# End stage of an attention and sign-weight layer: tiles turned by DMA instead of TensorE, half of the final add on GpSimd

## The edit

The eight TensorE transposes of a tile and ScalarE's copy of their result out of PSUM are gone. ScalarE issues one DMA that reads `xn2` in SBUF and writes it turned into `xn2T` in SBUF, which now has three buffers. VectorE adds only the left half of the product; ScalarE copies the right half out of PSUM into `ft`, and GpSimd adds it to `xt`, in turn with its adds of `b_out` for tiles 13 to 15. The store waits for both halves. The order of the sign passes around the first two tiles shifts accordingly.

```diff
@@ -135,7 +135,8 @@
     xt = [at(f"xt{i}", [128, D], F32, xt_home[i]) for i in range(NTO)]
     o_last = o_yr + 8192 * ((NB - 5) % YB)
     xn2 = [at(f"xn2{i}", [128, D], BF16, o_last + 2048 * i) for i in range(2)]
-    xn2T = [at(f"xn2T{i}", [128, D], BF16, o_last + 4096 + 2048 * i) for i in range(2)]
+    xn2T = [at(f"xn2T{i}", [128, D], BF16, o) for i, o in enumerate([o_last + 4096, o_last + 6144, o_sq + 2048])]
+    ft = [at(f"ft{i}", [128, 512], F32, o_k[1] + 2048 * i) for i in range(2)]
     bns2 = [at(f"bns2{i}", [128, 12], F32, o_sq + 1024 + 64 * i) for i in range(2)]
     mv2 = [at(f"mv2{i}", [128, 2], F32, o_sq + 1152 + 32 * i) for i in range(2)]
     rs2 = [at(f"rs2{i}", [128, 1], F32, o_sq + 1216 + 32 * i) for i in range(2)]
...
-    pT1 = [pA[0][:].bitcast(BF16), pA[1][:].bitcast(BF16)]
...
     s_xn2 = sem("xn2")
-    s_pt2 = sem("pt2")
-    s_x2t = sem("x2t")
+    s_x2t = [sem(f"x2t{i}") for i in range(3)]
     s_f = sem("ffn")
-    s_y = sem("y_done")
+    s_ft = sem("ffn_copied")
+    s_y = sem("y_left_done")
+    s_yr = sem("y_right_done")
@@ -317,7 +318,8 @@
         for t in range(NEARLY, NTO):
             sync.dma_start(out=xt[t][:], in_=x_h[t * 128:(t + 1) * 128, :]).then_inc(s_xt[t], 16)
         for t in range(NTO):
-            sync.wait_ge(s_y, 2 * t + 2)
+            sync.wait_ge(s_y, t + 1)
+            sync.wait_ge(s_yr, t + 1)
             sync.dma_start(out=y_h[t * 128:(t + 1) * 128, :], in_=xt[t][:]).then_inc(s_out, 16)
         sync.wait_ge(s_out, 16 * NTO)
 
@@ -533,28 +535,17 @@
                                       start=(p == first), stop=(p == NPAIR - 1))
             i.then_inc(s_o, 1)
 
-        def transpose_x(t):
-            tensor.wait_ge(s_xn2, t + 1)
-            if t < 2:
-                tensor.wait_ge(s_h, NACC - 1 + t)
-            if t >= 2:
-                tensor.wait_ge(s_x2t, t - 1)
-            for c in range(NCH):
-                i = tensor.transpose(pT1[t % 2][:, c * 128:(c + 1) * 128],
-                                     xn2[t % 2][:, c * 128:(c + 1) * 128], ident[:])
-            i.then_inc(s_pt2, 1)
-
         def ffn(t, half):
             if half == 0:
-                tensor.wait_ge(s_x2t, t + 1)
+                tensor.wait_ge(s_x2t[t % 3], 16 * (t // 3 + 1))
             if t == 0 and half == 0:
                 tensor.wait_ge(s_pe, 2 * NEARLY)
             if t >= 1:
-                tensor.wait_ge(s_y, 2 * t - 1 + half)
+                tensor.wait_ge(s_y if half == 0 else s_ft, t)
             for c in range(NCH):
                 if t == 0 and half == 0:
                     tensor.wait_ge(s_sg, c + 1)
-                i = tensor.matmul(ppb[half], xn2T[t % 2][:, c * 128:(c + 1) * 128],
+                i = tensor.matmul(ppb[half], xn2T[t % 3][:, c * 128:(c + 1) * 128],
                                   sgn[c][:, half * 512:(half + 1) * 512],
                                   start=(c == 0), stop=(c == NCH - 1))
             i.then_inc(s_f, 1)
@@ -595,17 +586,11 @@
                 weighted_v(late + 1, (0, 1), 0 if early or extra and 0 <= j < 60 else 4)
             if NB <= b < NB + 2:
                 out_proj(b - NB)
-            if b == NB + 2:
-                transpose_x(0)
 
         out_proj(2)
         for t in range(NTO):
             ffn(t, 0)
-            if 0 < t < NTO - 1:
-                transpose_x(t + 1)
             ffn(t, 1)
-            if t == 0:
-                transpose_x(1)
             if t + 3 < NTO:
                 out_proj(t + 3)
 
@@ -810,21 +795,18 @@
             vector.tensor_scalar(out=nm2[t % 2][:], in0=mv2[t % 2][:, 0:1], scalar1=-1.0, scalar2=None,
                                  op0=ALU.mult).then_inc(s_nm2, 1)
 
-        def add_ffn(t, half):
-            vector.wait_ge(s_f, 2 * t + half + 1)
+        def add_left(t):
+            vector.wait_ge(s_f, 2 * t + 1)
             vector.wait_ge(s_xn2, t + 1)
-            vector.tensor_tensor(out=xt[t][:, half * 512:(half + 1) * 512], in0=ppb[half],
-                                 in1=xt[t][:, half * 512:(half + 1) * 512], op=ALU.add).then_inc(s_y, 1)
+            vector.tensor_tensor(out=xt[t][:, 0:512], in0=ppb[0], in1=xt[t][:, 0:512], op=ALU.add).then_inc(s_y, 1)
 
         for t in range(NTO + 2):
             if t < NTO:
                 residual(t)
             if t >= 2:
-                add_ffn(t - 2, 0)
+                add_left(t - 2)
             if t < NTO:
                 stats(t)
-            if t >= 2:
-                add_ffn(t - 2, 1)
             if t == 1:
                 sums_turned(NACC - 1)
                 inverse_sums(NACC - 1)
@@ -930,27 +912,35 @@
             if t == 0:
                 scalar.wait_ge(s_av, NU - 8)
             if t >= 2:
-                scalar.wait_ge(s_pt2, t - 1)
+                scalar.wait_ge(s_x2t[(t - 2) % 3], 16 * ((t - 2) // 3 + 1))
             scalar.activation(out=xn2[t % 2][:], in_=xt[t][:], func=AF.Identity, bias=ns2[t % 2][:],
                               scale=rs2[t % 2][:]).then_inc(s_xn2, 1)
 
-        def copy_turned(t):
-            scalar.wait_ge(s_pt2, t + 1)
+        def turn(t):
+            scalar.wait_ge(s_xn2, t + 1)
+            if t >= 3:
+                scalar.wait_ge(s_f, 2 * t - 4)
+            scalar.dma_start(out=xn2T[t % 3][:].rearrange("p (c s) -> p c s", s=128), in_=xn2[t % 2][:],
+                             transpose=True).then_inc(s_x2t[t % 3], 16)
+
+        def copy_right(t):
+            scalar.wait_ge(s_f, 2 * t + 2)
             if t >= 2:
-                scalar.wait_ge(s_f, 2 * t - 2)
-            scalar.activation(out=xn2T[t % 2][:], in_=pT1[t % 2], func=AF.Copy).then_inc(s_x2t, 1)
+                scalar.wait_ge(s_yr, t - 1)
+            scalar.activation(out=ft[t % 2][:], in_=ppb[1], func=AF.Copy).then_inc(s_ft, 1)
 
         signs(0, 3)
         deviation(0)
-        signs(3, 6)
-        copy_turned(0)
-        signs(6, 7)
+        turn(0)
+        signs(3, 7)
         deviation(1)
+        turn(1)
         signs(7, 8)
-        copy_turned(1)
-        for t in range(2, NTO):
-            deviation(t)
-            copy_turned(t)
+        for t in range(2, NTO + 2):
+            if t < NTO:
+                deviation(t)
+                turn(t)
+            copy_right(t - 2)
 
     def gpsimd_prog(gpsimd):
         gpsimd.dma_start(out=Wkq[:], in_=wkq_h[0]).then_inc(s_wkq, 16)
@@ -1003,10 +993,21 @@
                 else:
                     gpsimd.dma_start(out=woutb[:], in_=wout_h).then_inc(s_wo, 16)
 
-        gpsimd.wait_ge(s_bo, 16)
-        for t in range(NEARLY, NTO):
+        def add_right(t):
+            gpsimd.wait_ge(s_ft, t + 1)
+            gpsimd.wait_ge(s_xn2, t + 1)
+            gpsimd.tensor_tensor(out=xt[t][:, 512:D], in0=ft[t % 2][:], in1=xt[t][:, 512:D],
+                                 op=ALU.add).then_inc(s_yr, 1)
+
+        def add_bout(t):
+            gpsimd.wait_ge(s_bo, 16)
             gpsimd.wait_ge(s_xt[t], 16)
             gpsimd.tensor_tensor(out=xt[t][:], in0=xt[t][:], in1=boutb[:], op=ALU.add).then_inc(s_xb, 1)
+
+        for t in range(NTO):
+            if t < NTO - NEARLY:
+                add_bout(NEARLY + t)
+            add_right(t)
 
     with es:
         with nc.Block() as block:
```

## What the kernel has to compute

```python
P = layernorm(x) @ W_in + b_in            # 16 heads x (Q, K, V, G) of 64
W = (EPS + cdist(Q, K)) ** -2
W = W / (EPS + sum(W, -1))
x = x + (G * (W @ V)) @ W_out + b_out
x = x + layernorm(x) @ sign(weight).T     # the end stage
```

## Where the time went without the edit

| | |
|---|---|
| time, median of 3 runs | 2067.06 us (2066.57 to 2068.28) |
| profiled execution: its own time, its span | 2067.18 us, 2065.6 us |
| cores | 2062.5 to 2065.6 us, granted clock 0.997 to 0.999 |
| 1985 to 2012 us: busy of 27 us | PE 26.0, DVE 22.85, ACT 16.2, POOL 2.6 |
| 2030 to 2052 us: busy of 22 us | PE 22.0, DVE 12.4, ACT 8.25, POOL 0 |
| VectorE half add of 128x512 (L816), mean | 0.692 us, x32 |
| ScalarE copy of the turned tile out of PSUM, 128x1024 (L941), mean | 1.024 us, x16 |
| TensorE turns, 128x128 each (L543) | x128, eight a tile |

### Its profile

The page is one execution under the profiler, slowest core; times in us unless marked ns, Lnnn a source line. Parts: engine busy times, 40 slices in busy tenths (PEclk is TensorE's granted clock), DMA queues, the critical chain, the costliest instruction groups (busy, mean ns, idle before and its releaser), DMA issues.

```text
span 2065.6 us, 27970 instructions; the slowest of 8 cores (2062.5 to 2065.6 us)
## 1 busy us (share of the span) xinstructions
PE 1700.2 (82%) x7284; PEld 596.6 (29%) x7284; DVE 1749.2 (85%) x2003; ACT 1967.4 (95%) x1705; POOL 1897.0 (92%) x578
## 2 busy tenths in 40 slices
PE   5978878888888878888888878888888878899888
PEld 2422232222322222222322232222322222222234
DVE  6878888888888888888888888888888888888886
ACT  3699999999999999999999999999999999999964
POOL 4389999999999999999999999999999999999930
PEclk9999999999999999999999999999999999999999
DMA  8600101001010101001010101001010004400022
GB/s 241 157 4 1 27 1 26 1 1 26 1 27 0 27 1 26 1 1 27 1 27 1 27 1 27 1 1 27 1 26 1 16 1 89 162 31 1 1 92 102
DMA packets 16453, 63.59 MB, mean 31 GB/s; under 512 B 3120, under 2 KB 3504, under 8 KB 15152
## 3 DMA queue, kind: packets, MB, share of 16 engines
q1 hardware_dynamic: 13088, 49.75, 8.2%
q0 software_dynamic: 3216, 12.06, 3.4%
HBM read 50.93 MB, written 8.39 MB: 29 GB/s over the span
## 4 chain that ended last, share of the span: by engine, by line
ACT 51%; issue 17%; DVE 16%; PE 13%; DMA 1%; ACTq 1%; DVEq 0%; SPq 0%
ACT yr L894 28%; ACT yr L900 23%; DVE yr L690 12%; PE pS L407 5%; PE pp L331 3%; PE pA L509 2%; PE pp L557 1%; DMA xst<-x 1%; PE pS L530 1%; DVE bns L674 1%; PE pS L380 1%; DVE bns L803 0%; ACTq L889 0%; ACT xn L934 0%; PE pA L348 0%
## 5 line engine op out<-in xcount | busy, mean ns | idle before, releaser
L986 POOL TENSOR_TENSOR wr<-yr 128x2048 bf16<-128x2048 f32 x512 | 1839.2, 3599 | 20.2 <-ACT yr L900 8.3
L690 DVE SCALAR_TENSOR_TENSOR yr<-yr,pS 128x1024 f32<-128x1024 f32 x1024 | 1204.1, 1216 | 250.7 <-ACT yr L894 243.8
L894 ACT ACTIVATE yr<-pS 128x1024 f32<-128x1024 f32 x1024 | 1029.5, 1091 | 5.1 <-PE pS L407 4.5
L900 ACT ACTIVATE yr<-yr 128x2048 f32<-128x2048 f32 x512 | 1014.2, 1981 | 0.0
L407 PE MATMUL pS<-Qh,Kh 68*128 68x512 bf16 x2048 | 607.4, 377 | 319.4 <-DVE yr L690 316.4
L509 PE MATMUL pA<-wr,Vs 128*128 128x512 bf16 x2048 | 695.1, 380 | 0.5 <-POOL wr L986 0.5
L407 PEld LDWEIGHTS pS<-Qh,Kh 68*128 68x128 bf16 x2048 | 134.4, 96 | 741.6 <-issue 733.9
L509 PEld LDWEIGHTS pA<-wr,Vs 128*128 128x128 bf16 x2048 | 186.2, 96 | 310.2 <-issue 113.0
L331 PE MATMUL pp<-XnT,Wvg 128*128 128x512 bf16 x768 | 222.4, 378 | 0.9 <-ACT Vs L863 0.9
L331 PE MATMUL pp<-XnT,Wkq 128*128 128x512 bf16 x768 | 211.5, 382 | 2.4 <-DVE sq L639 1.3
L331 PEld LDWEIGHTS pp<-XnT,Wkq 128*128 128x128 bf16 x768 | 73.1, 97 | 95.3 <-issue 26.4
(11 more groups left out here) (73 smaller groups left out, 796.6 us busy)
## 6 DMA issues: line engine op xcount, KB each, us to landing
xst<-x SPq DMA_DIRECT2D x32, 512.0 KB, 5.6
xt<-x SPq DMA_DIRECT2D x16, 512.0 KB, 15.0
y<-xt SPq DMA_DIRECT2D x16, 512.0 KB, 2.6
Kh<-st SPq DMA_DIRECT2D x14, 512.0 KB
Wkq<-w_kq POOLq DMA_DIRECT2D x8, 512.0 KB, 5.6
Wvg<-w_vg POOLq DMA_DIRECT2D x8, 512.0 KB, 5.5
wffn<-w_ffn SPq DMA_DIRECT2D x1, 4096.0 KB, 37.7
Qh<-st SPq DMA_DIRECT2D x14, 256.0 KB
```

The source lines that it names most:

```text
L690: vector.scalar_tensor_tensor(out=yr[:, o:o + 1024], in0=yr[:, o:o + 1024], scalar=0.5 / EPS, in1=pS[u % 2][:], op0=ALU.add, op1=ALU.mult) ...
L894: scalar.activation(out=yr[:, o:o + 1024], in_=pS[u % 2][:], func=AF.Abs_reciprocal_sqrt).then_inc(s_p1, 1)
L900: scalar.activation(out=yr[:, o:o + 2048], in_=yr[:, o:o + 2048], func=AF.Abs_reciprocal_sqrt, bias=EPS * EPS, scale=2.0 * EPS).then_inc(s ...
L986: gpsimd.tensor_tensor(out=wr[b % YB][:], in0=yr[:, o:o + 2048], in1=yr[:, o:o + 2048], op=ALU.mult).then_inc(s_sq, 1)
```

## Timing with the edit

The kernel now needs 1.2% more time.

The changed kernel took 2086.9 us in its fastest execution and 2087.3 us in the next, where the kernel before took 2066.6 to 2068.3: about 20 us more. The ratio is 1.0121 with a 95% interval of 1.0082 to 1.016. Some executions of every kernel had one die at a lower clock, and one of these (2106.3 us) is still in the ratio above, so the text goes by fastest executions and by profiles in which all cores kept 0.99 of the clock. The metric is that of the slowest core; the median of the eight cores' spans went from 2064.6 to 2080.6 us, which is 16 us more.

A forecast was written before the change was run, and what follows sets the result against it. Until about 1963 us ScalarE and GpSimd bind, then a chain of waits with no engine full. Loop +4.3, lost turns -1.3, bare landing +1.4 and last half +1.1 sum to +5.5 us: 2072 us, range 2061 to 2086.

The forecast's parts named there:

- the landing of the transposes: Last 100 us: DMA time L from issue to landing, put at 4 us; above 3.0 each microsecond costs 0.5 us a tile.
- the change takes the turns, one product and the out-projection off this loop: Loop of 9.32 us for two tiles: left product 1.73, 4.57 us and L remain, 6.3 + L.
- the same sum: All terms of the forecast added: +5.5 us, some of it slack elsewhere.
- 0.4 for the loop: Loop over some nine tiles in the last 100 us: forecast 0.48 x 9 = 4.3 us more, with L at 4 us.
- -1.3: Last three full out-projection tiles: bound by TensorE, they lose their turns, 0.45 us each.
- +0.5: End, before the last two products: L stands bare where turns and one product took 2.6 us; forecast +1.4 us.
- +1.1: Last half at the end: copy about 0.6 us and GpSimd's add about 1.2, where VectorE took 0.69.

## Afterwards

### Why the prediction was wrong

It had 2072 us, 5 us slower, in a range up to 2086; the time was 2087 us, 20 us slower. The side was right, but the cause named, the landing of the transposes, was not the one that acted.

**The step that failed: "the change takes the turns, one product and the out-projection off this loop".** The loop meant is the one of waits that came round every 9.32 us for two tiles before the change; what was left of it was put at the left product, VectorE's add and statistics, ScalarE's normalising pass, and the landing of the transpose. The change took the three off that loop and left the right product and the out-projection in another that it had newly tied. The prediction followed the turned tile, but not the right half. The half of PSUM that the right product writes is free only when ScalarE has copied it, and in ScalarE's order of instructions the copy of tile t - 2 stands behind normalising tile t and behind the issue of its transpose. So the round is, from the end of the left product: 4.57 us to the end of normalising, about 0.13 of gaps, 1.25 of issue, 0.1 of gaps, copy 0.6 and 0.15 to TensorE, right product 1.89, out-projection 0.43, left product 1.74: 10.9 us for two tiles, by rows that were all there to be counted but for the issue. The trace has 10.89 against 9.32 before, with 14.6 us of TensorE waiting for the copy between 1990 and 2042 us and 0.2 for a landing.

**The main cause of the 20 us** is this detour of the right half over a copy that waits in ScalarE's queue behind the normalising pass and the issue of a transpose; it accounts for about 10 of them. With the right half back on VectorE, and the transposes left as DMAs, the kernel took 2076.5 us instead of 2086.9. With 1.25 us of issue taken out of ScalarE's queue by letting SyncE issue the same transposes it took 2075.8, and the round fell from 10.89 to 9.93 us. With the detour alone, the tiles turned by TensorE as before, it took 2093.1 us: 26 us slower than the kernel before, without a single DMA transpose (there the copy stood behind ScalarE's copy of the turned tile, and TensorE's turns stood between the two products, 12.6 us for two tiles). The other 10 us are the transposes' own (6 by the median of the cores in the profiled execution): with these alone the round was 9.94 us, the last two products stood bare behind a landing (2.57 us of idle), and ScalarE's two issues at the start held up the sign passes. With the right half on VectorE and the transposes issued by SyncE the kernel took 2071.6 us, so 5 us over the kernel before stayed even so. The two parts don't simply add, since each hides some of the other's wait.

**The landing was put at 4 us and took 3.1** in the median (3.0 to 4.6). This term was too large by 0.9 us, and yet it is what kept the forecast on the slower side: with 3.1 the same sum comes to about +0.7 us (0.4 for the loop, -1.3, +0.5, +1.1), which is no change. That the side came out right is in part luck. The remaining loop left out gaps as well: with the landing really on the loop, a round was 9.9 us, not 6.3 + 3.1 = 9.4, as the product took 1.90 us rather than 1.73 to where the chain leaves it, and 0.24 passed from the landing to the first matmul and 0.13 from the pass to the issue.

**The issue was priced at nothing** as time of ScalarE's queue. In the trace of the changed kernel a transpose holds the issuing engine's queue for 1.25 us, more than the 1.02 us copy of the turned tile that it replaced. ScalarE was thus not relieved at all: in place of that copy it had 1.25 us of issue and a 0.6 us copy.

**The clock wasn't in the sum.** Before the change TensorE had gaps under 1 us between 1985 and 2050 us and a granted clock of 1.00. The gaps of 2.3 to 3.9 us that the change opens were followed in four places by matmuls at the lower of the two levels, 1.2 instead of 2.4 GHz, and in three others (2.39, 2.43 and 2.96 us) not. The 24 matmuls at the end, which before took 5.2 us, took 8.0. By the mean granted clocks of these four stretches this is at most 9 us of the 20 on the slowest core. It is counted here as a consequence of the longer gaps, since it came only behind them; no run shows it apart from them. The Trainium skill, page "TensorE: Matmul & The Clock Gate", Part 1, says that "the default state is throttled, and activity releases the throttle"; the traces agree, with 3.92 us of idle, then nine matmuls in 4.00 us where nine took 2.10 before the change, and the full clock again from 1990 us on.

**What held:** that no engine was full and that a loop of waits set the pace; that the three tiles with a full out-projection are bound by TensorE and lose their turns (6.9 us a tile at the full clock instead of 7.35, though the first of them ran partly at the lower clock, so that from the right product of tile 10 to the left of tile 13 the changed kernel took 20.8 us where it had taken 19.9); and that the last half costs more over copy and GpSimd, 0.60 + 1.27 us for 0.69. The part from the end of the last product to the end of the span grew by 2.1 us, forecast 1.1; the rest is in handing over and in the last store. The other term of the end, 1.4 us for a bare landing before the last two products, did not act as forecast: the last three products waited for the copy instead, and from the end of the last normalising pass to the end of the last product it took 10.3 us, 4.3 more than before, 2.8 of it in slower matmuls.

Open: how much is lost at the lower clock varies by core and execution, and no run held the clock fixed. From 1984 us on the mean granted clock was 0.90 on the slowest core and 0.97 on the shortest, whose span was 7.9 us less. So the 9 us are an upper bound for four stretches of one core, and the whole change cost 16 us by the median of the cores.

### What to carry to other kernels

When work moves to another engine, write down that engine's instruction order and ask of each buffer who frees it, and what stands ahead of that instruction in the queue: an engine with 40% of its time to spare, as ScalarE had before the change (16.2 us busy of 27), can still put a late copy into everyone's loop. A DMA transpose was not free for the engine that issued it, 1.25 us each here; issue it from a queue that has nothing urgent behind it. And price a new gap before TensorE twice, once as wait and once as the slower matmuls that may follow.

### What the runs showed of the hardware

- A DMA transpose of a 128x1024 bf16 tile from SBUF to SBUF held the issuing queue for about 1.25 us: 1.247 to 1.454 us on ScalarE in the changed kernel, 1.302 to 3.057 (median 1.312) on ScalarE with the right half back on VectorE, 1.232 to 1.675 (median 1.238) on SyncE with the right half on VectorE. It landed 3.1 us after its issue began in the median (3.5 where ScalarE copied before it normalised); behind loads of x it took 7.3 to 8.8 us at worst. The store of twice the bytes landed in 2.7. The Trainium skill, page "Advanced Engine Details and Errata", section "X-Bar Transpose (TRN2)", says that such transposes are as fast as regular DMAs; at this size the rows don't bear that out.
- It moves in small packets. The DMA queues of the kernel after have one for the transposes (packets, MB, share of 16 engines):

```profile
q10 hardware_dynamic: 16896, 4.20, 1.1%
```

  That is 1056 packets a tile of about 250 bytes each, and the mean DMA share from 1990 to 2040 us was 0.47, with the plain stores at work too. From 1975 to 2086 us the transposes' queue took 20.3% of the 16 engines' time for 4.00 MB, the queue of the plain stores and loads 23.8% for 9.96 MB: 2.1 times the time for each byte.
- Not every gap costs clock. With tiles turned by TensorE and the right half on its detour, TensorE idled 1.81 us in every 6.30 us, and from 2000 to 2040 us the granted clock stayed at 1.00.
